# Copying the products of W_uv and W_o out of PSUM: ScalarE alone, or VectorE and ScalarE in turn

**Profiler page.** How to read it: one execution, slowest core, us unless ns; L and a number is a source line. 1 busy time by engine, 2 the same in 40 slices (tenths; PEclk the granted TensorE clock), 3 DMA queues, 4 the chain that set the end, 5 groups by cost and what they waited for, 6 DMA issues and landing times.

```text
span 685.1 us, 11605 instructions
## 1 busy us (share of the span) xinstructions
PE 625.5 (91%) x4489; PEld 457.4 (67%) x4489; DVE 520.8 (76%) x835; ACT 337.4 (49%) x771; POOL 218.2 (32%) x195
## 2 busy tenths in 40 slices
PE   5999999999989996869999999999999999978753
PEld 5699967876777662358859678586785867735321
DVE  1897899899889887553574796987979879777574
ACT  1677665565566666303505346183461734533333
POOL 2143431441243022054161544624346243020110
PEclk9999999999999999879999999999999999998985
DMA  9978592353245523063010101011010110000000
GB/s 299 417 192 184 150 160 48 106 144 88 65 89 138 186 94 101 8 161 34 7 41 7 41 1 48 0 33 30 1 60 0 33 30 1 14 0 14 0 13 28
DMA packets 39919, 52.53 MB, mean 77 GB/s; under 512 B 26010, under 2 KB 30401, under 8 KB 38329
## 3 DMA queue, kind: packets, MB, share of 16 engines
q1 hardware_dynamic: 32377, 34.50, 18.0%
q0 software_dynamic: 7488, 17.29, 10.4%
HBM read 43.25 MB, written 4.16 MB: 69 GB/s over the span
## 4 chain that ended last, share of the span: by engine, by line
PE 47%; DVE 6%; ACT 1%; issue 1%; POOL 0%; DVEq 0%
PE ring L1231 14%; PE ring L1162 7%; PE ring L1249 4%; PE ring L1168 4%; PE s_ps L1198 3%; PE ring L1269 3%; PE ring L1221 3%; PE ring L1150 2%; PE s_ps L1193 2%; PE ring L1184 1%; PE ring L1179 1%; PE ring L1210 1%; DVE w_in L84 1%; DVE hq L89 1%; PE ring L1257 1%
## 5 line engine op out<-in xcount | busy, mean ns | idle before, releaser
L641 PE MATMUL proj_ps<-x_t,w_in 128*128 128x224 f32 x512 | 108.3, 366 | 7.0 <-DMA w_in<-in_w_qk 6.9
L257 POOL DMA_INDIRECT rows_kv<-key_table,row_idx x64 | 64.2, 1003 | 149.7 <-PE ring L1221 95.4
L1231 PE MATMUL ring<-w_in,oc_t 128*112 128x512 f32 x256 | 111.2, 592 | 0.0
L641 PEld LDWEIGHTS proj_ps<-x_t,w_in 128*128 128x128 f32 x512 | 96.5, 194 | 10.9 <-issue 6.9
L838 ACT ACTIVATE prob<-score_ps,smax 112x112 f32<-112x112 f32 x256 | 65.9, 367 | 52.2 <-DVE smax L912 52.2
L1231 PEld LDWEIGHTS ring<-w_in,oc_t 128*112 128x112 f32 x256 | 45.1, 177 | 60.8 <-issue 60.5
L1105 POOL TENSOR_TENSOR w_in<-w_in,up 112x1024 f32<-112x1024 f32 (+1 forms) x14 | 29.0, 2091 | 97.5 <-ACT w_in L1385 97.5
L912 DVE TENSOR_REDUCE smax<-score_ps 112x8 f32<-112x896 f32 x32 | 34.8, 1088 | 17.3 <-PE score_ps L662 16.9
L1389 ACT ACTIVATE up<-w_in,hs 112x1408 f32<-112x1408 f32 x7 | 10.3, 1470 | 69.6 <-DVE hs L1519 69.6
L919 DVE TENSOR_REDUCE ssum<-prob 112x8 f32<-112x896 f32 x32 | 34.3, 1071 | 4.8 <-ACT prob L838 4.8
L135 POOL DMA_INDIRECT raw<-in_w_gate,order x11 | 16.0, 1457 | 67.7 <-ACT summ L159 62.2
(11 more groups left out here) (173 smaller groups left out, 1347.9 us busy)
## 6 DMA issues: line engine op xcount, KB each, us to landing
rows_kv<-in_ctx_t SPq DMA_DIRECT2D x8, 750.0 KB, 5.0
w_in<-in_w_o SPq DMA_DIRECT2D x4, 1024.0 KB, 5.2
w_in<-in_w_qk SPq DMA_DIRECT2D x3, 1024.0 KB, 14.4
raw<-in_w_down POOLq DMA_DIRECT2D x4, 704.0 KB, 7.4
key_table<-key_rows POOLq DMA_DIRECT2D x8, 281.2 KB, 7.1
x_t<-in_x_t SPq DMA_DIRECT2D x4, 448.0 KB, 4.2
x_all<-in_x SPq DMA_DIRECT2D x1, 1792.0 KB, 11.7
out<-x_all SPq DMA_DIRECT2D x8, 224.0 KB, 2.2
```

The source lines that it names most:

```text
L257: pool.indirect_dma_start(rows_kv[half][:, t, :], None, table[:], bass.IndirectOffsetOnAxis(row_idx[:, b * NT + t:b * NT + t + 1], 0))\
L641: mm = pe.matmul(r[:, i * 2 * T:(i + 1) * 2 * T], wqk[:, j, 2 * e + i, c, :], x_t[pair % 2][:, c, :], start=(c == 0), stop=(c == DC - 1))
L1231: mm = pe.matmul(r[0:T, :], oc_t[:, h].rearrange("p g q -> p (g q)"), wvo[:, h, :], start=(h == 0), stop=(h == NH - 1))
```

**Old kernel.**

- median of 3 runs: 685.72 us (685.47 to 686.79)
- profiled execution, own time: 686.94 us
- its span in the profile: 685.1 us
- busy: TensorE matmul, VectorE, ScalarE, GpSimd: 91%, 76%, 49%, 32%
- mean granted TensorE clock: 0.965
- the 16 products, two matmuls each (line 740): 240.5 to 291.8 us
- their 16 copies by ScalarE (line 863): 574 to 660 ns each
- first matmul of the second stage: 296.55 us

**Computes.**

```python
x = _layernorm(x + attn(x, q1_w, k1_w, q2_w, k2_w, v_w, o_w, lambda_param))   # softmax1 - lambda * softmax2
x = _layernorm(x + xattn(x, ctx_2048, itok, W_kvc, W_dq, W_uq, W_qr, W_uk, W_kr, W_uv, W_o))
x = _layernorm(x + ffn(x, w_gate, w_up, w_down, ...))
# in xattn, with KVC = 128, 16 heads of 128:
v = (kv_c @ W_uv).reshape(b, lk, H, HD)
out = einsum('bhqk,bkhd->bqhd', attn, v).reshape(b, lq, H * HD) @ W_o
```

**Change tried.** The products with an odd number are copied from PSUM to SBUF by VectorE (`tensor_copy`), those with an even number by ScalarE as before. On VectorE the copies of steps 28 and 29 (1, 3 and 5) stand behind the step's normalisation (`combine`), those of steps 30 and 31 (7, 9 and 11) ahead of it; 13 stands behind the normalisation of x for the first six batches, 15 behind that of the last two. TensorE's order, and the order of the ring, are the same.

```diff
+            def product_drain(h):
+                return "AD"[h % 2]
...
                 if s > LAST_P:
                     for h in values_at(s):
-                        put("O", (h,), "A")
+                        put("O", (h,), product_drain(h))
...
             put("S", (), "A")
-            put("O", (13,), "A")
-            put("O", (14,), "A")
+            put("O", (13,), product_drain(13))
+            put("O", (14,), product_drain(14))
             put("J", (B - 1,), "D")
-            put("O", (15,), "A")
+            put("O", (15,), product_drain(15))
...
 @block.scalar
                         for h in values_at(s):
-                            store_product(h)
+                            if product_drain(h) == "A":
+                                store_product(h)
...
                 norm_deviation(act, 0, 0)
-                store_product(13)
                 store_product(14)
                 store_heads(STEPS - 1)
                 pieces.scale(act, STEPS + 1)
                 norm_deviation(act, 0, 1)
-                store_product(15)
...
 @block.vector
+                def store_product(h):
+                    dve.wait_ge(fill, filled("O", h))
+                    dve.tensor_copy(wvo[:, h, :], ring_bank("O", h)).then_inc(drain_dve, 1)
...
                     round_piece(s)
                     pieces.inverse(dve, s + 1)
+                    if s > LAST_P:
+                        for h in values_at(s):
+                            if product_drain(h) == "D":
+                                store_product(h)
                     combine(s)
+                    if s <= LAST_P:
+                        for h in values_at(s):
+                            if product_drain(h) == "D":
+                                store_product(h)
...
                 add_y(B - 2)
                 normalise_x(dve, 0, 0)
+                store_product(13)
                 add_y(B - 1)
                 norm_variance(dve, 1)
                 normalise_x(dve, 0, 1)
+                store_product(15)
                 round_piece(STEPS + 1)
```

**Outcome.** Change in run time: +1.4%.

| | kernel before | changed kernel | ratio, 95% interval |
|---|---|---|---|
| first timing | 685.60 us (4 runs) | 694.70 us (4 runs, 692.27 to 698.33) | 1.0136 (1.0078 to 1.0195) |
| second timing | 686.30 us (13 runs) | 693.38 us (4 runs, 690.82 to 697.03) | 1.0106 (1.0061 to 1.0150) |
| profiled execution: own time, span | 686.94, 685.1 us | 692.34, 690.5 us | |
| busy: VectorE, ScalarE, TensorE matmul | 520.8, 337.4, 625.5 us | 525.9, 333.6, 624.3 us | |
| first matmul of the second stage | 296.55 us | 302.66 us | |

The kernel is slower by 7 to 9 us. The changed kernel's eight runs lie between 690.8 and 698.3 us, where those of before, all timings together, lie between 684.2 and 687.0 us. That spread is itself part of the result, and the experiment with product 13 alone shows where a part of it comes from.

What follows compares the result with a forecast made beforehand. Bound: a loop of TensorE, ScalarE and VectorE, where TensorE cannot make the next but one product until its PSUM bank is copied out. Terms 3.9 + 2.7 + 0.7 = 7.3 us slower gave 693.0 us, range 689.0 to 697.0.

Steps and rivals of the forecast that it cites:

- Product 8 starts no earlier: Step 30: TensorE's 4.34 us wait brings no gain, as ScalarE still copies product 6 behind its scaling of a weight piece.
- 3.9 us by the maximum of step 31: Steps 28 to 31: late VectorE copies delay the next maximum from 269.50 to 273.4, 3.9 us, 1.0 through step 29 included.
- step 31 keeps this: Step 31: the 3.9 us delay at the start of its maximum was claimed to remain through the step.
- 2.7 us at the last join: End of first stage: copy of 13 behind the normalisation of x starts the last join at 290.0 instead of 287.30.
- 0.7 us for the copy of 15: End of first stage: the copy of 15 comes before the last rounding, whose final row closes the stage, 0.7 us.

**Why the prediction was right, and where its sizes were off.**

The forecast was 693.0 us, slower, by 7.3 us in three terms, all of them late copies in VectorE's order. The time was 694.7 and, in a second timing, 693.4 us, and the first stage of the profiled execution grew by 6.96 us.

**Main cause.** VectorE runs its instructions in the listed order. The change put the copy of product 9 ahead of a softmax normalisation that others waited for, so VectorE stood 5.20 us for the product and the normalisation began 6.5 us late, of which the 3.32 us that VectorE had waited ahead of the next maximum took up a part; and it put the copy of product 13 behind a 2.83 us normalisation of x that nothing was waiting for yet, so that TensorE stood 3.48 us instead of 0.62 ahead of the last join, which needs that PSUM bank. (A stand, below, is such a stretch in which an engine waits.) With the copies of steps 30 and 31 (7, 9 and 11) moved behind the normalisation, still on VectorE, the normalisation began at 263.42 us, the next maximum came 2.0 us earlier, and the kernel took 689.68 us (four runs, 689.1 to 691.1) where the changed kernel's eight runs lie between 690.8 and 698.3. With 13 and 15 given back to ScalarE as well, the kernel took 686.22 us against 686.30 before (ratio 0.9999, 0.9986 to 1.0013) with six of the eight copies still on VectorE. For 7, 9 and 11 the order is therefore the cause, not the engine and not the added work. For 13 it is shown that its copy in that place costs the stand; that it would be free in another place on VectorE was not run. VectorE waited 1.14 us just before that normalisation, while product 13 was finished at about 288.1 us (an estimate, half of the 1.98 us that 13 and 14 took from 287.13), so a 0.69 us copy might have fitted there.

**"Product 8 starts no earlier": right.** TensorE's 4.34 us stand in step 30 looks like what a second copying engine should remove. It is 4.34 us in the changed kernel too, because ScalarE still copies product 6 and does so behind its scaling of a weight piece. Half the copies moved, but not the one that ended the wait.

**"3.9 us by the maximum of step 31": right there, but not kept.** Counted from the first product of step 28 that maximum came 3.96 us late, 0.87 us of it from the copies of 1 and 3 in step 28 (1.0 was estimated); products 8 and 9 took 3.75 us where 3.33 were counted, and smaller errors made up for it. The join of batch 6 began 4.61 us late. The step that failed is "step 31 keeps this": the join then took 5.25 us instead of 6.25, and behind it 3.62 us were left. TensorE's mean granted clock over that join was 0.58 before and 0.69 now: the later join ran less of its time at the half level. In these two lines the granted clock stands third from the end, before and then changed:

```profile
277.28:283.50 6.22, 6.22 (x10) 2.39 (x11) 1.12 (x8) 0.00 (x0) 0.00 (x0) 0.58 0.03 6
```

```profile
281.04:286.20 5.16, 5.16 (x9) 2.08 (x10) 1.28 (x8) 0.00 (x0) 0.00 (x0) 0.69 0.00 0
```

In the six profiles with 7, 9 and 11 on VectorE this join took 5.10 to 5.38 us, in the two without 6.25 and 5.81; what in the new order raises the clock is open. With 7, 9 and 11 alone on VectorE the term was 1.4 us (0.5 to 3.1 by the interval).

**"2.7 us at the last join": the stand was right, the term was too small.** The stand grew by 2.86 us. But the join was counted at its full speed, and behind this stand it does not always have it. In four profiles with the stand of 3.48 us the join took 3.66, 3.66, 5.36 and 6.40 us; in four with 0.62 us it took 3.69 us each time. With product 13 alone moved the kernel lost 5.5 us (2.7 to 6.9), and in its profile 2.86 us were the stand and 2.71 us the join, slower at a mean granted clock of 0.56.

**"0.7 us for the copy of 15": near.** Between the last join and the second stage the changed kernel needs 9.74 us where it needed 9.25: 0.5 us.

**The sum held partly by luck: two errors cancelled** in the first profile: 3.96 + 0.65 (products of step 31 at a mean granted clock of 0.64 and 0.50, where it was 1.00 and 0.74) - 0.99 (a faster join of batch 6) + 2.85 + 0.49 = 6.96 us. In the changed kernel's second profile, with the last join at 5.36 us, the stage was 8.51 us longer than before. The rest of the spread goes with the granted clock: the changed kernel's four slowest runs (694.3 to 698.3 us) all had a mean of 0.956, its four fastest (690.8 to 692.5 us) 0.961 to 0.965. Over some 690 us a clock lower by 0.007 is 4.8 us of full-speed time, an estimate from these numbers, and about the distance between the two groups. The one pair with profiles (692.3 and 694.3 us) differs by less, 1.9 us: 1.55 us more in the first stage, 1.33 us more in the second, 0.98 us less ahead of step 28. Of the slow group only the run of 694.3 us has a profile; where the three at 697 to 698 us lost their time was argued from the clock, not seen. With 7, 9 and 11 moved behind the normalisation, which keeps the 3.48 us stand, all four runs had 0.968 and stayed under 691.1 us; why that kernel was spared is open.

**What to carry to other kernels.**

Before a copy is moved to an engine with idle time, ask what stands behind it in that engine's order and what ahead of it: a copy that waits for TensorE belongs behind the work that others need, and a copy that TensorE waits for belongs ahead of work that nobody needs yet (here the first was run; the second is argued from the stand of 3.48 us). Find which copy ends the stand that is to go, and move that one (here that of product 6; it was not run). A new stand of TensorE is priced by its length and also by the speed of the matmuls behind it, so compare the duration of the next matmuls, not only their start.

**What was not expected of the hardware.**

The same eight matmuls of the last join, behind the same stand of 3.48 us, ran at three speeds. The stretch of the join in the changed kernel, in its second profile, and with only product 13 moved; columns: stretch, length, busy time (and instructions) of TensorE, its weight loads, VectorE, ScalarE and GpSimd, then the granted clock as a share of full speed, DMA share and GB/s:

```profile
292.92:296.50 3.58, 3.58 (x9) 1.57 (x10) 0.00 (x0) 0.00 (x0) 0.00 (x0) 1.00 0.00 0
```

```profile
291.78:297.10 5.32, 5.32 (x9) 2.16 (x10) 0.00 (x0) 0.00 (x0) 0.00 (x0) 0.68 0.00 0
```

```profile
289.02:295.30 6.28, 6.28 (x9) 2.52 (x10) 0.00 (x0) 0.00 (x0) 0.00 (x0) 0.56 0.00 0
```

A mean of 1.00 is the level of 2.4 GHz throughout, 0.56 almost all at 1.2 GHz; TensorE had stood still for 3.48 us before each. So a stand that costs 2.86 us by itself costs 2.9 to 5.6 us, and where it varies like this the runs can spread with it. The Trainium skill ("TensorE: Matmul & The Clock Gate", section "What's actually happening") says that "the default state is throttled, and activity releases the throttle", and that the point of change varies from run to run. The granted clocks of 1.00, 0.68 and 0.56 behind equal stands agree with such a variation.

VectorE's copy of a product took 0.69 us, ScalarE's 0.60 us (medians 692 and 597 ns in the changed kernel, 128 x 512 float32 out of PSUM), so the moved copies also became a little longer. The Trainium skill ("Advanced Engine Details and Errata", section "The Read-Write Bubble") says that "ScalarE is closer to PSUM, VectorE is closer to SBUF"; these two durations agree, but no run shows that this is their reason.
